# A row attention kernel on one core: the odd column's order laid out anew

## The chip, the cores and the metric

One core of one Trainium2 chip. The metric is device time in microseconds (us) of one launch; the kernel before took 4246.94 us (median of three runs, 4246.87 to 4248.51).

## The reference

x is 1 x 256 x 256 x 256 (row s, column i, channel c), float32. Group norm over 32 groups of channels, then a layer norm with weights, give m_norm; then, for every column i on its own, attention over its 256 rows with 8 heads of 32 channels:

```python
q, k, v = heads(m_norm @ wq.T), heads(m_norm @ wk.T), heads(m_norm @ wv.T)   # masked by msa_mask
gate = sigmoid(heads(m_norm @ wg.T + bg))
logits = einsum('bihqd,bihkd->bihqk', q, k) / sqrt(32)        # masked pairs: -1e9
o = einsum('bihqk,bihkd->bihqd', softmax(logits), v) * gate
x = x + transpose(o @ wo.T + bo)
```

## The kernel before

256 columns are worked in 128 pairs; `body` (one for each engine, lines 290, 408, 483, 682 and 893) handles the even column 2p and then the odd column 2p+1 of pair p, and `over_pairs` (line 196) runs it as two written-out pairs, a loop over two pairs each time, and four written-out pairs at the end. The engines run their own lists in order and meet through semaphores; nothing plans the order but these hand-written lists.

What one column needs, in the program's names:

- **z** (the normalised x) is made by GpSimd (POOL) for the pair p+2 or p+3: `scale_x` (line 345, the multiply at line 350), `shift_x` (356), then, after VectorE's row statistics (`row_statistics`, 598), `make_z` (362). TensorE transposes it (`zt`, lines 776 to 781); ScalarE and VectorE drain it as a high and a low part (438, 630).
- **Projections** q, k, v, g for pair p+1 or p+2 are `run_job` calls on TensorE (767 to 812): six matmuls of 512 columns for q, k and g, twelve of 256 for v and out. They use two PSUM banks in turn (`BANK`), and each job waits until the bank's last content is drained.
- **stack_q** and **stack_k** (239, 247) are DMAs on SyncE's queue (SP) that copy the drained q and k into the heads' stacks, three parts for each of four blocks g of heads: 12 DMAs each. `stack_k` is called in two portions around `load_rsum`.
- **SM units** (`run_sm`, 823): four units of four matmuls for the scores of which VectorE takes the maxima (`maxes`, 611). Unit u waits for the maxima of the unit before it, and in an even column for the stack's DMAs.
- **The shift**: TensorE transposes the maxima (`run_shift`, 814), VectorE splits them (`split_shift`, 617), ScalarE's queue sends them into the q stack (`send_shift`, 456).
- **ST units** (`run_st`, 841): the scores again, key by query, with the shift as a row; ScalarE exponentiates them (`exps`, 448). The first waits for the shift's DMAs.
- **PV** (`run_weighted`, 854), the **row sums**: POOL adds the probabilities in pairs (`add_keys`, 394), TensorE sums (`run_sums`, 869), VectorE inverts (`reciprocal`, 652), ScalarE's queue stores to DRAM (`store_rsum`, 463), and SP loads them back spread out (`load_rsum`, 259), behind a wait for that store.
- **Output**: VectorE's `gate` (658), POOL's `normalise` (382) and `og_lo`, ScalarE's `og_hi`, the out job, and VectorE's addition to the residual tile xb. SP loads xb (`load_residual`, 232), POOL adds bo to it (`add_bo`, 376), SP stores it two pairs later.

SP's list in one pair is: store the output of p-2; stack_k blocks 0 and 1 of pair p+1; load_rsum of the odd column 2p-1; stack_k blocks 2 and 3; load the residual xb; load_rsum of the even column 2p; wait until `scale_x` of pair p+3 is done, load x for p+4; wait until q of pair p+2 is drained (line 308), load its mask; stack_q of p+2. SP's waits are in order: what stands behind one waits too.

POOL's list in one pair is: make_z; add_keys of the even column twice; normalise and og_lo of the odd column before; add_bo; add_keys(odd, 0); scale_x; add_keys(odd, 1); shift_x; normalise and og_lo of the even column.

In the odd column TensorE ran ST0, SM0, both z transposes, ST1, SM1, out, SM2, ST2, q0, SM3, ST3, q1, shift, k0, PV, sums, k1. VectorE's q drain (line 634) of the second half stands behind `split_shift`, both before and after the change.

Of the kernel before, what the change touches and what calls it, by code (L numbers as in the profile page):

```python
# [32 lines left out]
def build_msa(nc, x, mask, ln_w, ln_b, wq, wk, wv, wg, bg, wo, bo, out):  # L33
# [23 lines left out]
    with ctx:  # L57
# [67 lines left out]
        zt = [sb("zt_hi", [P, NC, 2 * S], F32R), sb("zt_lo", [P, NC, 2 * S], F32R)]  # L125
# [83 lines left out]
        def _(sp):  # L209
# [80 lines left out]
            def body(pair, half, par, first, left):  # L290
                if not (isinstance(pair, int) and pair < 2):
                    store_out(pair - 2, par)
                if left >= 1:
                    stack_k(pair + 1, 1 - par, (0, 1))
                if not first:
                    load_rsum(2 * pair - 1, 1)
                if left >= 1:
                    stack_k(pair + 1, 1 - par, (2, 3))

                sp.wait_ge(s_stored[par], 16 * half + 1)  # L300
                load_residual(pair, half, par)
                load_rsum(2 * pair, 0)
                if left >= 4:
                    sp.wait_ge(s_affine, 2 * pair + 7)
                    load_x(pair + 4)
                if left >= 2:

                    sp.wait_ge(s_drained["q"], 2 * pair + 6)
                    load_mask(pair + 2, par)
                    stack_q(pair + 2, par)  # L310
# [121 lines left out]
        def _(act):  # L432
# [30 lines left out]
            def store_rsum(c, b):  # L463
                act.wait_ge(s_rsum, c + 1)
                act.dma_start(rsum_rows[b], rsum[:, :]).then_inc(s_rsum_stored, 16)
# [17 lines left out]
            def body(pair, half, par, first, left):  # L483
                c = 2 * pair
# [13 lines left out]
                    og_hi(c - 1, 1)  # L498

                c = 2 * pair + 1  # L500
                exps(c, 0)
                if left >= 2:
                    drain_hi("zt", 0, pair + 2, par)
                exps(c, 1)
                if left >= 2:
                    drain_hi("zt", 1, pair + 2, par)
                store_rsum(c - 1, 0)
                exps(c, 2)
                if left >= 2:
                    drain_hi("q", 0, pair + 2, par)  # L510
                exps(c, 3)
                if left >= 2:
                    drain_hi("q", 1, pair + 2, par)
                if left >= 1:
                    send_shift(c + 1, 0, 1 - par)
                if left >= 2:
                    drain_hi("k", 0, pair + 2, par)
                og_hi(c - 1, 0)
                if left >= 2:
                    drain_hi("k", 1, pair + 2, par)  # L520
# [6 lines left out]
        def _(dve):  # L527
# [154 lines left out]
            def body(pair, half, par, first, left):  # L682
                c = 2 * pair
# [17 lines left out]

                c = 2 * pair + 1
                reciprocal(c - 1)
                if left >= 1:
                    maxes(c + 1, 0)
                if left >= 2:
                    drain("zt", 0, pair + 2, par)
                if left >= 1:
                    maxes(c + 1, 1)
                if left >= 2:  # L710
                    drain("zt", 1, pair + 2, par)
                if not first:
                    drain("out", 1, pair - 1, 1 - par)
                if left >= 1:
                    maxes(c + 1, 2)
                gate(c - 1, 0, pair, par)
                if left >= 1:
                    maxes(c + 1, 3)
                if left >= 2:
                    drain("q", 0, pair + 2, par)  # L720
                if left >= 1:
                    split_shift(c + 1)
                if left >= 2:
                    drain("q", 1, pair + 2, par)
                if left >= 2:
                    drain("k", 0, pair + 2, par)
                if left >= 3:
                    row_statistics(pair + 3)
# [9 lines left out]
        def _(pe):  # L738
# [84 lines left out]
            def run_sm(c, col, half, par, unit):  # L823
# [2 lines left out]
                    pe.wait_ge(s_max, 4 * c + unit)  # L826
                if col == 0:

                    for g in ((0,), (1,), (2, 3), ())[unit]:
                        pe.wait_ge(s_stack[par][g], 96 * (half + 1))  # L830
                    if unit == 0:
                        pe.wait_ge(s_mask_row[par], 16 * (half + 1))
# [54 lines left out]
            for unit in range(4):  # L887
                run_sm(0, 0, 0, 0, unit)
# [4 lines left out]
            def body(pair, half, par, first, left):  # L893
                c = 2 * pair
# [10 lines left out]

                c = 2 * pair + 1
                next_half = half if par == 0 else half + 1
                run_st(c, 1, par, 0)
                if left >= 1:
                    run_sm(c + 1, 0, next_half, 1 - par, 0)  # L910
                if left >= 2:
                    run_job("zt", 0, pair, 2, par)
                    run_job("zt", 1, pair, 2, par)
                run_st(c, 1, par, 1)
                if left >= 1:
                    run_sm(c + 1, 0, next_half, 1 - par, 1)
                if not first:
                    run_job("out", 1, pair, -1, par)
                for unit in (2, 3):
                    if left >= 1:  # L920
                        run_sm(c + 1, 0, next_half, 1 - par, unit)
                    run_st(c, 1, par, unit)
                    if left >= 2:
                        run_job("q", unit - 2, pair, 2, par)
                if left >= 1:
                    run_shift(c + 1)
                if left >= 2:
                    run_job("k", 0, pair, 2, par)
                run_weighted(c, 1, pair, par)
                run_sums(c, left >= 1)  # L930
                if left >= 2:
# [31 lines left out]
```

## Time and profile before

| | us |
|---|---|
| median of the runs (4246.87 to 4248.51) | 4246.94 |
| the profiled execution's own time | 4254.26 |
| its span | 4252.5 |
| PE busy (matmul) | 3860.5 (91%) |
| PE weight load busy | 3217.0 (76%) |
| DVE (VectorE) busy | 3117.6 (73%) |
| ACT (ScalarE) busy | 1822.0 (43%) |
| POOL (GpSimd) busy | 3406.5 (80%) |

The first 300 us or so are the statistics of the group norm; from then on the slices of the span look alike to the end. PE is TensorE's matmul, PEld its weight load, SPq and ACTq the DMA-issuing queues of SyncE and ScalarE. A matmul's row shows a modelled end, with a tail that overlaps the next one, so stages of TensorE are measured here from start to start.

### The profile page before, as it was taken

To read this page: it belongs to the slowest core of one execution; us is meant where nothing else is said; L and a number is where in the kernel's file an instruction comes from. 1 tells how busy PE (TensorE), PEld (TensorE's weight loads), DVE (VectorE), ACT (ScalarE), POOL (GpSimd) and SP (SyncE) were. 2 spreads that over 40 slices of the span, in tenths; PEclk is the share of its full clock that TensorE was granted. 3 is DMA by queue.
4 is the path that set the end of the run, shared out by engine and by line. 5 is a ranking of instruction groups with operands and counts; after the bars stand their busy time and mean duration, and the time that the engine had idled before them with its cause. 6 is when DMAs were issued, how large, how long until landed. Compare 5 with 4: busy or idle time off the path is not lost.

```text
span 4252.5 us, 104616 instructions
## 1 busy us (share of the span) xinstructions
PE 3860.5 (91%) x36896; PEld 3217.0 (76%) x36896; DVE 3117.6 (73%) x5327; ACT 1822.0 (43%) x2305; POOL 3406.5 (80%) x1937
## 2 busy tenths in 40 slices
PE   0039999999999999999999999999999999999997
PEld 0037888888888888888888888888888888888886
DVE  7946777777777777777777777777777777777775
ACT  0014444444444444444444444444444444444443
POOL 0037888888888888888888888888888888888886
PEclk6569999999999999999999999999999999999998
DMA  7826666666666666667666666666666666666664
GB/s 302 353 68 162 169 184 170 182 170 182 175 177 180 173 182 171 185 168 185 167 185 169 185 169 181 176 178 179 173 182 172 186 169 185 169 184 170 185 165 123
DMA packets 439286, 764.39 MB, mean 180 GB/s; under 512 B 69452, under 2 KB 108492, under 8 KB 437196
## 3 DMA queue, kind: packets, MB, share of 16 engines
q1 hardware_dynamic: 394200, 742.98, 63.2%
q10 hardware_dynamic: 45056, 21.00, 1.8%
q8 instruction: 19, 0.31, 0.0%
q14 instruction: 11, 0.09, 0.0%
HBM read 272.70 MB, written 84.16 MB: 84 GB/s over the span
## 4 chain that ended last, share of the span: by engine, by line
PE 28%; SPq 19%; issue 16%; POOL 14%; DMA 12%; DVE 9%; ACTq 1%; ACT 1%; POOLq 0%; DVEq 0%
SPq L244 11%; PE psum L788 9%; SPq L252 6%; PE psum L836 6%; PE psum L849 5%; DMA rsum_all<-rsum_rows 5%; DMA qs<-shift 4%; POOL key_sums L399 4%; POOL xn L356 3%; PE psum L809 3%; PE psum L799 2%; POOL og L387 2%; POOL og_lo L391 2%; DMA xs<-in_x_dram 2%; POOL xn L350 2%
## 5 line engine op out<-in xcount | busy, mean ns | idle before, releaser
L614 DVE TENSOR_REDUCE neg_max<-psum 128x4 f32<-128x1024 f32 x1024 | 1251.1, 1222 | 150.6 <-PE psum L836 131.5
L453 ACT ACTIVATE probs<-psum 128x1024 f32<-128x1024 f32 x1024 | 1048.3, 1024 | 677.6 <-PE psum L849 676.6
L399 POOL TENSOR_TENSOR key_sums<-probs 128x1024 f32<-128x1024 f32 x512 | 1220.7, 2394 | 24.9 <-ACT probs L453 22.3
L836 PE MATMUL psum<-ks,qs 97*128 97x256 f32 x4096 | 697.6, 293 | 68.0 <-DVE neg_max L614 59.5
L849 PE MATMUL psum<-qs,ks 99*128 99x256 f32 x4096 | 682.2, 289 | 40.7 <-DMA qs<-shift 34.8
L836 PEld LDWEIGHTS psum<-ks,qs 97*128 97x128 f32 x4096 | 576.1, 190 | 162.1 <-DVE neg_max L614 125.2
L849 PEld LDWEIGHTS psum<-qs,ks 99*128 99x128 f32 x4096 | 560.2, 190 | 87.8 <-DMA qs<-shift 61.6
L469 ACT ACTIVATE og_hi<-og 128x512 fp32r<-128x512 f32 x256 | 161.7, 632 | 1031.5 <-POOL og L387 1031.5
L864 PE MATMUL psum<-probs,v 128*32 128x256 f32 x8192 | 496.8, 383 | 1.2 <-issue 1.2
L379 POOL TENSOR_TENSOR xb<-xb,bo_row 128x1024 f32<-128x1024 f32 x128 | 307.6, 2403 | 224.1 <-DMA xb<-in_x_dram 224.1
L391 POOL TENSOR_TENSOR og_lo<-og,og_hi 128x512 fp32r<-128x512 f32 x256 | 327.7, 1280 | 189.9 <-ACT og_hi L469 189.9
L656 DVE RECIPROCAL rsum<-psum 128x128 f32<-128x128 f32 x256 | 244.1, 953 | 247.1 <-PE psum L879 247.1
L387 POOL TENSOR_TENSOR og<-og_raw,rsum_all 128x512 f32<-128x512 f32 x256 | 329.6, 1287 | 89.8 <-DMA rsum_all<-rsum_rows 84.8
L601 DVE BATCH_NORM_STATS2 row_stats<-xn 128x6 f32<-128x256 f32 x512 | 180.0, 414 | 286.5 <-POOL xn L356 286.5
L864 PEld LDWEIGHTS psum<-probs,v 128*32 128x32 f32 x8192 | 240.2, 110 | 198.0 <-issue 49.4
L350 POOL TENSOR_TENSOR xn<-xt,gn_scale_row 128x1024 f32<-128x1024 f32 x128 | 307.0, 2398 | 32.6 <-PE psum L780 31.3
L809 PE MATMUL psum<-w_hi_o,og_hi 128*128 128x256 f32 x1024 | 312.5, 305 | 8.6 <-POOL og_lo L391 7.5
L356 POOL TENSOR_TENSOR xn<-xn,gn_shift_row 128x1024 f32<-128x1024 f32 x128 | 305.4, 2386 | 0.2
L799 PE MATMUL psum<-w_lo_v,zt_hi 128*128 128x256 f32 x1024 | 290.0, 283 | 0.0
L799 PE MATMUL psum<-w_hi_v,zt_lo 128*128 128x256 f32 x1024 | 289.3, 283 | 0.0
L799 PE MATMUL psum<-w_hi_v,zt_hi 128*128 128x256 f32 x1024 | 288.3, 282 | 0.1
L634 DVE SCALAR_TENSOR_TENSOR stage_k<-psum,bias_k,stage_k 128x512 fp32r<-128x512 f32 x256 | 191.2, 747 | 131.9 <-ACT stage_k L440 131.9
(127 smaller groups left out, 8112.1 us busy)
## 6 DMA issues: line engine op xcount, KB each, us to landing
qs<-stage_q SPq DMA_DIRECT2D x1536, 128.0 KB, 2.4
ks<-stage_k SPq DMA_DIRECT2D x1536, 128.0 KB, 3.0
xs<-in_x_dram SPq DMA_DIRECT2D x16, 4096.0 KB, 12.3
xt<-in_x_dram SPq DMA_DIRECT2D x128, 512.0 KB, 4.1
xb<-in_x_dram SPq DMA_DIRECT2D x128, 512.0 KB, 3.6
rsum_all<-rsum_rows SPq DMA_DIRECT2D x256, 256.0 KB, 3.0
out_dram<-xb SPq DMA_DIRECT2D x128, 512.0 KB, 2.9
rsum_rows<-rsum ACTq DMA_DIRECT2D x256, 64.0 KB, 2.3
```

Of the source, the lines that this page charges most:

```text
L244: sp.dma_start(dst.bitcast(F32), stage["q", part][32 * g:32 * g + 32, :, :].bitcast(F32))\
L356: nc.gpsimd.tensor_tensor(xn[:, :, :], xn[:, :, :], shifts, ALU.add).then_inc(s_affine, 1)
L387: nc.gpsimd.tensor_tensor(og[:, :, :], og_raw[:, :, :], rsum_all[:, b], ALU.mult).then_inc(s_og, 1)
L391: nc.gpsimd.tensor_tensor(ogt[b][1][:, :, :], og[:, :, :], ogt[b][0][:, :, :].bitcast(F32), ALU.subtract)\
L399: nc.gpsimd.tensor_tensor(key_sums[:, m, :, :], probs[:, m, 0, :, :], probs[:, m, 1, :, :], ALU.add)\
L453: nc.scalar.activation(probs[:, unit // 2, unit % 2, :, :].rearrange("p g q -> p (g q)"), st_psum.rearrange("p b n -> p (b n)"), ACT.Exp). ...
L614: nc.vector.tensor_reduce(dst, sm_psum.rearrange("p h (q k) -> p h q k", q=NQ), X, ALU.max, negate=True)\
L799: last = nc.tensor.matmul(ps[:, q * HD:(q + 1) * HD], lhs, w[:, c, :], start=(n == 0), stop=(n == 5))
L809: last = nc.tensor.matmul(ps[:, q * C:(q + 1) * C], ogt[number][a][:, m, q * P:(q + 1) * P], w[:, m, :], start=(n == 0), stop=(n == 5))
L836: last = nc.tensor.matmul(sm_psum[:, h, q * S:(q + 1) * S], qs[par][0:ROWS_MAX, head, col * S + q * P:col * S + (q + 1) * P], ks[par][0:RO ...
L849: last = nc.tensor.matmul(st_psum[:, g // 2, (g % 2) * S:(g % 2 + 1) * S], ks[par][0:ROWS_ALL, 4 * m + g, col * S + k * P:col * S + (k + 1 ...
L864: last = nc.tensor.matmul(o_psum[32 * g:32 * g + 32, m * S:(m + 1) * S], vt[par][:, col, k, h:h + HEAD_DIM], probs[:, m, k, g, :], start=( ...
```

## The change

Nothing is added or removed in number: the instructions of one pair are the same, in another order. On TensorE the z transposes go to the head of the odd column, right behind the even column's PV and sums; the out job and q0 and q1 each go one place forward against the score units; k0 goes ahead of the maxima's transposes, which now stand right before PV. VectorE's and ScalarE's lists follow (the gate goes behind the fourth maxima, z's drains ahead of the maxima and the exponentials). On SP, load_rsum of the odd column now stands behind one block of stack_k and not two, and SM unit 1 waits for blocks 1, 2 and 3 together.

```diff
--- before.py
+++ after.py
@@ -291,11 +291,11 @@
                 if not (isinstance(pair, int) and pair < 2):
                     store_out(pair - 2, par)
                 if left >= 1:
-                    stack_k(pair + 1, 1 - par, (0, 1))
+                    stack_k(pair + 1, 1 - par, (0,))
                 if not first:
                     load_rsum(2 * pair - 1, 1)
                 if left >= 1:
-                    stack_k(pair + 1, 1 - par, (2, 3))
+                    stack_k(pair + 1, 1 - par, (1, 2, 3))
 
                 sp.wait_ge(s_stored[par], 16 * half + 1)
                 load_residual(pair, half, par)
@@ -498,23 +498,23 @@
                     og_hi(c - 1, 1)
 
                 c = 2 * pair + 1
+                if left >= 2:
+                    drain_hi("zt", 0, pair + 2, par)
                 exps(c, 0)
-                if left >= 2:
-                    drain_hi("zt", 0, pair + 2, par)
-                exps(c, 1)
                 if left >= 2:
                     drain_hi("zt", 1, pair + 2, par)
                 store_rsum(c - 1, 0)
+                exps(c, 1)
+                if left >= 2:
+                    drain_hi("q", 0, pair + 2, par)
                 exps(c, 2)
                 if left >= 2:
-                    drain_hi("q", 0, pair + 2, par)
+                    drain_hi("q", 1, pair + 2, par)
                 exps(c, 3)
                 if left >= 2:
-                    drain_hi("q", 1, pair + 2, par)
+                    drain_hi("k", 0, pair + 2, par)
                 if left >= 1:
                     send_shift(c + 1, 0, 1 - par)
-                if left >= 2:
-                    drain_hi("k", 0, pair + 2, par)
                 og_hi(c - 1, 0)
                 if left >= 2:
                     drain_hi("k", 1, pair + 2, par)
@@ -701,28 +701,27 @@
 
                 c = 2 * pair + 1
                 reciprocal(c - 1)
+                if left >= 2:
+                    drain("zt", 0, pair + 2, par)
                 if left >= 1:
                     maxes(c + 1, 0)
                 if left >= 2:
-                    drain("zt", 0, pair + 2, par)
+                    drain("zt", 1, pair + 2, par)
                 if left >= 1:
                     maxes(c + 1, 1)
-                if left >= 2:
-                    drain("zt", 1, pair + 2, par)
                 if not first:
                     drain("out", 1, pair - 1, 1 - par)
                 if left >= 1:
                     maxes(c + 1, 2)
+                if left >= 2:
+                    drain("q", 0, pair + 2, par)
+                if left >= 1:
+                    maxes(c + 1, 3)
                 gate(c - 1, 0, pair, par)
                 if left >= 1:
-                    maxes(c + 1, 3)
-                if left >= 2:
-                    drain("q", 0, pair + 2, par)
-                if left >= 1:
                     split_shift(c + 1)
                 if left >= 2:
                     drain("q", 1, pair + 2, par)
-                if left >= 2:
                     drain("k", 0, pair + 2, par)
                 if left >= 3:
                     row_statistics(pair + 3)
@@ -826,7 +825,7 @@
                     pe.wait_ge(s_max, 4 * c + unit)
                 if col == 0:
 
-                    for g in ((0,), (1,), (2, 3), ())[unit]:
+                    for g in ((0,), (1, 2, 3), (), ())[unit]:
                         pe.wait_ge(s_stack[par][g], 96 * (half + 1))
                     if unit == 0:
                         pe.wait_ge(s_mask_row[par], 16 * (half + 1))
@@ -905,27 +904,31 @@
 
                 c = 2 * pair + 1
                 next_half = half if par == 0 else half + 1
-                run_st(c, 1, par, 0)
-                if left >= 1:
-                    run_sm(c + 1, 0, next_half, 1 - par, 0)
                 if left >= 2:
                     run_job("zt", 0, pair, 2, par)
                     run_job("zt", 1, pair, 2, par)
-                run_st(c, 1, par, 1)
-                if left >= 1:
-                    run_sm(c + 1, 0, next_half, 1 - par, 1)
+                run_st(c, 1, par, 0)
+                if left >= 1:
+                    run_sm(c + 1, 0, next_half, 1 - par, 0)
                 if not first:
                     run_job("out", 1, pair, -1, par)
-                for unit in (2, 3):
-                    if left >= 1:
-                        run_sm(c + 1, 0, next_half, 1 - par, unit)
-                    run_st(c, 1, par, unit)
-                    if left >= 2:
-                        run_job("q", unit - 2, pair, 2, par)
+                run_st(c, 1, par, 1)
+                if left >= 1:
+                    run_sm(c + 1, 0, next_half, 1 - par, 1)
+                if left >= 2:
+                    run_job("q", 0, pair, 2, par)
+                if left >= 1:
+                    run_sm(c + 1, 0, next_half, 1 - par, 2)
+                run_st(c, 1, par, 2)
+                if left >= 2:
+                    run_job("q", 1, pair, 2, par)
+                if left >= 1:
+                    run_sm(c + 1, 0, next_half, 1 - par, 3)
+                run_st(c, 1, par, 3)
+                if left >= 2:
+                    run_job("k", 0, pair, 2, par)
                 if left >= 1:
                     run_shift(c + 1)
-                if left >= 2:
-                    run_job("k", 0, pair, 2, par)
                 run_weighted(c, 1, pair, par)
                 run_sums(c, left >= 1)
                 if left >= 2:
```

## Rows read from the trace of the kernel before

**Rows 1.** The page, first part: busy time of each engine, its share, and instructions.

```profile
PE 3860.5 (91%) x36896; PEld 3217.0 (76%) x36896; DVE 3117.6 (73%) x5327; ACT 1822.0 (43%) x2305; POOL 3406.5 (80%) x1937
```

**Rows 2.** Line 233, SP's loads of xb, 350 to 4050 us: count, first and last start.

```profile
L233 SPq DMA_DIRECT2D xb<-in_x_dram x121: 393/428/593, 359.5 to 4040.4; - x121
```

**Rows 3.** Timeline of SP's queue: start us, us, line, operation, count.

```profile
2013.60 0.59 SPq L264 DMA_DIRECT2D rsum_all<-rsum_rows  x1
...
2030.74 0.76 SPq L257 DMA_DIRECT2D ks<-mask_rows  x1
2031.61 7.71 SPq L244 DMA_DIRECT2D qs<-stage_q  x12
...
2040.58 4.03 SPq L252 DMA_DIRECT2D ks<-stage_k  x6
2044.74 0.58 SPq L264 DMA_DIRECT2D rsum_all<-rsum_rows  x1
...
2049.80 0.39 SPq L233 DMA_DIRECT2D xb<-in_x_dram  x1
2053.90 0.56 SPq L264 DMA_DIRECT2D rsum_all<-rsum_rows  x1
```

**Rows 4.** Timeline of POOL: residual add and two scale_x.

```profile
2053.56 2.41 POOL L379 TENSOR_TENSOR xb<-xb,bo_row 128x1024 f32<-128x1024 f32 x1 [2.24 <-DMA xb<-in_x_dram]
...
2058.27 2.40 POOL L350 TENSOR_TENSOR xn<-xt,gn_scale_row 128x1024 f32<-128x1024 f32 x1
...
2088.25 2.41 POOL L350 TENSOR_TENSOR xn<-xt,gn_scale_row 128x1024 f32<-128x1024 f32 x1
```

**Rows 5.** Timeline of DVE: the drain of q's second half, two pairs apart.

```profile
2029.82 0.73 DVE L634 SCALAR_TENSOR_TENSOR stage_q<-psum,bias_q,stage_q 128x512 fp32r<-128x512 f32 x1
...
2091.51 0.73 DVE L634 SCALAR_TENSOR_TENSOR stage_q<-psum,bias_q,stage_q 128x512 fp32r<-128x512 f32 x1
```

**Rows 6.** Timeline of PE: second SM unit (three pairs), then PV, ST0, shift.

```profile
2006.85 0.74 PE L836 MATMUL psum<-ks,qs 97*128 97x256 f32 x4 [0.66 <-DVE neg_max L614]
...
2037.07 0.74 PE L836 MATMUL psum<-ks,qs 97*128 97x256 f32 x4
...
2068.37 0.74 PE L836 MATMUL psum<-ks,qs 97*128 97x256 f32 x4 [0.66 <-DVE neg_max L614]
...
2077.28 1.93 PE L864 MATMUL psum<-probs,v 128*32 128x256 f32 x32
...
2080.65 0.73 PE L849 MATMUL psum<-qs,ks 99*128 99x256 f32 x4 [0.57 <-DMA qs<-shift]
...
2090.21 0.38 PE L820 MATMUL psum<-ident,neg_max 128*8 128x128 f32 x2
```

**Rows 7.** Timeline of PE: a six-matmul job, first matmul and what follows it.

```profile
2010.29 0.39 PE L788 MATMUL psum<-zt_hi,w_hi_g 128*128 128x512 f32 x1
...
2011.69 0.64 PE L836 MATMUL psum<-ks,qs 97*128 97x256 f32 x4
```

**Rows 8.** Timeline of ScalarE's queue: stores of the inverted sums (odd, odd, even).

```profile
2010.07 0.36 ACTq L465 DMA_DIRECT2D rsum_rows<-rsum  x1
...
2040.30 0.34 ACTq L465 DMA_DIRECT2D rsum_rows<-rsum  x1
...
2051.82 0.34 ACTq L465 DMA_DIRECT2D rsum_rows<-rsum  x1
```

**Rows 9.** Line 465, window 2040 to 2041 us: that odd store to landing.

```profile
DMA to landing us min/median/max: 2.9/2.9/2.9
```

**Rows 10.** Line 465, window 2051 to 2052.5 us: that even store to landing.

```profile
DMA to landing us min/median/max: 2.1/2.1/2.1
```

**Rows 11.** Who waited for whom, 300 to 4100 us: us in total, times, longest.

```profile
POOL og L387 <- DMA rsum_all<-rsum_rows: 80.2, 100, 1.7
...
PE psum L849 <- DMA qs<-shift: 33.2, 78, 2.5
```

**Rows 12.** One stretch (z transposes): us, busy of PE, PEld, DVE, ACT, POOL, granted clock, DMA, GB/s.

```profile
2020.00:2021.00 1.00, 1.00 (x11) 0.92 (x9) 0.78 (x1) 1.00 (x2) 0.49 (x1) 1.00 0.95 365
```

More of the change, by code:

```diff
@@ L500, in body @@
                 c = 2 * pair + 1
-                exps(c, 0)
                 if left >= 2:
                     drain_hi("zt", 0, pair + 2, par)
-                exps(c, 1)
+                exps(c, 0)
                 if left >= 2:
@@ L715, in body @@
                     maxes(c + 1, 2)
-                gate(c - 1, 0, pair, par)
+                if left >= 2:
+                    drain("q", 0, pair + 2, par)
                 if left >= 1:
                     maxes(c + 1, 3)
-                if left >= 2:
-                    drain("q", 0, pair + 2, par)
+                gate(c - 1, 0, pair, par)
                 if left >= 1:
@@ L907, in body @@
                 next_half = half if par == 0 else half + 1
+                if left >= 2:
+                    run_job("zt", 0, pair, 2, par)
+                    run_job("zt", 1, pair, 2, par)
                 run_st(c, 1, par, 0)
@@ L910, in body @@
                     run_sm(c + 1, 0, next_half, 1 - par, 0)
-                if left >= 2:
-                    run_job("zt", 0, pair, 2, par)
-                    run_job("zt", 1, pair, 2, par)
+                if not first:
+                    run_job("out", 1, pair, -1, par)
                 run_st(c, 1, par, 1)
@@ L916, in body @@
                     run_sm(c + 1, 0, next_half, 1 - par, 1)
-                if not first:
-                    run_job("out", 1, pair, -1, par)
-                for unit in (2, 3):
-                    if left >= 1:
-                        run_sm(c + 1, 0, next_half, 1 - par, unit)
-                    run_st(c, 1, par, unit)
-                    if left >= 2:
-                        run_job("q", unit - 2, pair, 2, par)
+                if left >= 2:
[10 more added lines that the diff above has]
+                    run_job("k", 0, pair, 2, par)
                 if left >= 1:
                     run_shift(c + 1)
-                if left >= 2:
-                    run_job("k", 0, pair, 2, par)
                 run_weighted(c, 1, pair, par)
```

## The prediction

> **What bounds the kernel now.** I read the page first. TensorE is busy 91% by matmuls and 76% by weight loads, POOL 80% [rows 1]; nobody is full, so the bound is a chain through several engines, and I looked for it by following one kind of event from pair to pair. The period of a pair comes from SP's loads of xb: 121 loads, the first at 359.5 us and the last at 4040.4 us, so 3680.9 / 120 = 30.67 us a pair [rows 2].
>
> In the timelines I call X the start of the second SM unit of the even column on TensorE. At 2006.85 and 2068.37 us it was released by VectorE's maxima [rows 6]; these stand behind the row statistics, and those behind POOL's shift_x. So X hangs on POOL, and POOL on SP. From one pair, forward: SP's mask load at 2030.74, 12 DMAs of stack_q from 2031.61, 6 of stack_k in 4.03 us from 2040.58, the load of the odd column's sums at 2044.74, 6 more of stack_k, the residual's load at 2049.80 [rows 3]. POOL waits 2.24 us for that residual and starts add_bo at 2053.56, 3.76 us after the issue; scale_x ends at 58.27 + 2.40 = 2060.67, 7.11 us later [rows 4]; X follows at 2068.37, 7.70 us later [rows 6]. Three loops close over this stretch.
>
> Loop A, SP and POOL alone: the end of scale_x lets SP load x, then mask, stack_q and the rest up to xb, then add_bo and the next scale_x. In the pair from 2060.67 to 88.25 + 2.41 = 2090.66 it took 29.99 us [rows 4]. The pair before took longer, because q's drain came later than scale_x (the next loop). I put loop A at 30.0 to 30.4 us a pair, 30.3 as the mean.
>
> Loop B, two pairs long: the second half of q is drained at 29.82 + 0.73 = 2030.55 us [rows 5], and SP, whose mask load stands behind that wait, issues it 0.19 later [rows 3]. The mask leads to xb after 19.06, to add_bo after 3.76, to scale_x's end after 7.11, to X after 7.70; X to the even PV at 2077.28 takes 8.91, PV and sums to ST0 at 2080.65 take 3.37, ST0 to the shift's transposes at 2090.21 9.56 [rows 6], and from there to the end of the q drain at 91.51 + 0.73 = 2092.24 2.03 [rows 5]. The sum is 61.69 us for two pairs, 30.85 a pair, by its slower specimen; the mean period is 30.67, so I take loop B as 30.6 and as what sets the pace now.
>
> Loop C: X leads to the store of the odd column's inverted sums (2040.30 - 2037.07 = 3.23 us) [rows 6, 8]; SP's load of these sums must wait for the store to land; then stack_k, xb, add_bo, scale_x and X again, in one pair. Today it has slack: SP reaches the load 4.44 us after the store's issue, at 2044.74 [rows 3, 8], and that store took 2.9 us to land [rows 9].
>
> **The change part by part.**
>
> z's transposes ahead of ST0. ST0 waited 0.57 us for the shift's DMA at 2080.65 [rows 6], 33.2 us over about 123 pairs, 0.27 a pair [rows 11]. The transposes need only z, made long before, and take about the wait and more, so the wait goes: 0.3 us off PV-to-transposes. Without that cover ST0 would wait as before.
>
> The order of out, units and q. Between ST0 and the shift stood 9.56 us [rows 6]. The same work from the first z transpose on, without the weight-load restarts after two waits, comes to less: by how much no row shows directly. At least nothing; at most the 0.6 us that the waits in it can hold. I take 0.2, since out still waits for z's first half to be drained and SM2 now comes only one job after SM1, so both restart.
>
> k0 ahead of the shift. A six-matmul job takes 11.69 - 10.29 = 1.40 us [rows 7]. It used to lie between shift and PV, beside VectorE's work; now it lies before the shift, and the q drain stays 2.03 us behind the shift's transposes, as it stands behind the split on VectorE. Queued behind that drain: SP's mask load and all of stack_q, then everything of SP's next pair. So loop B grows by 1.40 - 0.2 - 0.3 = 0.9 us in two pairs: 30.67 + 0.45 = 31.1 us a pair (bounds 1.40 - 0.6 - 0.3 = 0.5 and 1.40: 30.9 to 31.4). The shift's DMAs towards the next even column lose that 1.4 us of cover too, but PV, sums, k1 and SM0 still lie between, as much as the even column has today.
>
> Gate behind the fourth maxima: PV of the odd column waits for it, by my laying out at most 0.2 us, after the shift, so outside loops B and C.
>
> SP. One block (three DMAs) of stack_k stands ahead of the sums' load in place of two, three blocks behind it. At 4.03 / 6 = 0.67 us each that puts the load 2.0 us earlier and lengthens load-to-xb by 2.0. While the load's wait does not bite, the sum is zero. But it now bites. SP reached the load 4.44 us after the store in this pair and 13.60 - 10.07 = 3.53 after it in the pair before [rows 3, 8]; 2.0 less is 2.4 and 1.5, against 2.9 for the landing. SP then stands still with three blocks, the mask, stack_q and above all xb behind it. Loop C closes: the pair from X = 2037.07 to 2068.37 took 31.30; put 2.9 in place of 4.44 and add 2.0, and it is 31.8. The pair before, from 2006.85, took 30.22; with 2.9 for 3.53, plus 2.0, it is 31.6 [rows 6, 8, 9]. A store of an even column landed in 2.1 us with fewer stack DMAs about [rows 10], and SP issued the load 53.90 - 51.82 = 2.08 us after it, so at once on landing [rows 3, 8]. At 2.1 loop C would be 31.0 and 30.8, below loop B. The odd store is nearest to the odd rows: the output's store and stack DMAs are still issued beside it, only three fewer. I take 2.8 us: loop C is 31.6 us a pair.
>
> The earlier sums' load also helps POOL's normalise, which waited 80.2 us for it in all, 0.65 a pair [rows 11]; but POOL reaches add_bo and waits there for xb anyway (2.24 us in rows 4), so this is worth nothing.
>
> SM1's wait for blocks 1 to 3: their last DMA would be issued about X + 12.0 (3.2 + 2.8 + 6.0) and, if it lands like xb in 3.76 us, be there at X + 15.8; TensorE comes to SM1 at about X + 15.6. It costs 0.2 us of loop B, which has 0.5 to spare. Nothing.
>
> **Sum.** The longest loop sets the pace: 31.6 - 30.67 = 0.93 us a pair, for some 122 pairs: +113 us. Start, statistics and end stay. The profiled execution (4254.26 us, 7.3 over the median) would come to about 4368, the median to 4246.94 + 113 = 4360 us.
>
> **Rivals.**
>
> 1. The store lands sooner as SP pauses, and only loop B acts: 31.1 us a pair, 4246.94 + 0.43 x 122 = 4299 us. For it: the even store's 2.1 us. Against: the output's store is issued about 1 us ahead of it.
>
> 2. Faster: q's drain is no limit once TensorE has lost its waits, and loop A decides. Its place is SP's wait for q; price 30.3 - 30.67 = -0.37 x 122: 4202 us. It decides if q is drained no later than about 0.7 us behind scale_x's end and the sums are landed when SP arrives, within 1.5 to 2.4 us of the store. For it: the fast pair's 29.99 [rows 4]. Against: k0's 1.40 is larger than all that TensorE gets back.
>
> 3. The busiest engine decides: by occupancy that is POOL, its gap of 0.65 a pair before normalise goes, and 0.65 x 122 gives 4168 us. Against: the next gap on POOL, before add_bo, grows by as much. The Trainium skill's Perfetto Trace Analysis, Identifying the Most-Contended Engine, says to take the engine with the highest occupancy and optimize it first; by that rule this rival would be the forecast.
>
> 4. Clock: PV, sums and transposes now follow one another, and the granted clock falls from 2.4 to 1.2 GHz over the transposes. They hold about 0.9 us; doubled and on loop B that is 31.5, and loop C still rules: 4360. If the fall reached q's jobs too, 3 us more a pair: some 4700. Against: 1.00 was granted through the transposes, 0.8 us after a wait of TensorE [rows 6, 12]. The Trainium skill's TensorE: Matmul & The Clock Gate, Part 4, says that transposes do not count as busy for the clock in the same way; the trace here shows no fall at their present place.
>
> 5. No difference: the loops are padded elsewhere and the order is indifferent: 4247.
>
> **How the numbers follow.** Loop C 0.60; loop B alone 0.20; clock with a real fall 0.01; some other new wait, slower by over 150 us, 0.05; loop A 0.06; the busiest engine 0.03; no difference 0.05. A measurement of this kernel can tell about 0.2% (8.5 us) from no change. Faster 0.09, same 0.05, slower 0.86. The range holds loops B and C with their bounds: at the low end loop B at 30.95 (+34 us), 4281; at the high end loop C with a landing of 3.0 and a little jitter, 31.9 (+150), 4397. That leaves out the faster cases, the clock and the other waits, 0.15 to 0.2.
>
> **What would show it.** The period of SP's xb loads at 31.6. SP's load of the odd sums at once on the landing of the store, some 2.8 us behind its issue and in wait (loop C); in rival 1 the wait is near nothing and the mask's load follows the q drain by 0.19 us in every pair. ST0 without a wait for the shift. X released by VectorE's maxima in nearly every pair, after a TensorE wait of about 2 us (0.66 now, in half the pairs). POOL's wait for xb larger. I am wrong if the period falls under 30.67, or if SP's load of the odd sums never waits.

## The result and the profile after

Changed kernel: 4377.93 us median (4375.88 to 4379.93), beside 4247.73 (4246.87 to 4253.01) for the kernel before on the same chip: its time over that of before, with a 95% interval, is 1.0304 [1.0289, 1.032], 130 us slower; 4360 was forecast. All ratios below are of this kind, against runs of the kernel before made beside them. The profiled executions differ by 4374.0 - 4252.5 = 121.5 us. The first part of the page after has nearly the same busy times as [rows 1]; only the span around them grew:

```profile
PE 3838.4 (88%) x36896; PEld 3202.4 (73%) x36896; DVE 3125.8 (71%) x5327; ACT 1841.1 (42%) x2305; POOL 3400.7 (78%) x1937
```

SP's loads of xb, 350 to 4200 us:

```profile
L233 SPq DMA_DIRECT2D xb<-in_x_dram x122: 393/420/592, 357.6 to 4188.8; - x122
```

(4188.8 - 357.6) / 121 = 31.66 us a pair against 30.67 [rows 2]: 1.0 us in each of some 122 pairs is the whole difference. The mean granted clock of TensorE was 0.966 in both, so the clock has no part in it.

Where it is: SP's queue in the timeline after (start us, us, line, operation, count), beside [rows 3].

```profile
2017.80 0.76 SPq L257 DMA_DIRECT2D ks<-mask_rows  x1
2018.67 7.71 SPq L244 DMA_DIRECT2D qs<-stage_q  x12
2027.07 0.42 SPq L237 DMA_DIRECT2D out_dram<-xb  x1
2027.63 2.06 SPq L252 DMA_DIRECT2D ks<-stage_k  x3
2030.91 0.58 SPq L264 DMA_DIRECT2D rsum_all<-rsum_rows  x1
2031.54 6.02 SPq L252 DMA_DIRECT2D ks<-stage_k  x9
2037.84 0.39 SPq L233 DMA_DIRECT2D xb<-in_x_dram  x1
...
2049.52 0.75 SPq L257 DMA_DIRECT2D ks<-mask_rows  x1
```

The store that SP waits for, in ScalarE's queue, and the landing of that one store:

```profile
2027.93 0.35 ACTq L465 DMA_DIRECT2D rsum_rows<-rsum  x1
```

```profile
DMA to landing us min/median/max: 3.0/3.0/3.0
```

SP has issued its one block at 2027.63 + 2.06 = 2029.69 and stands until 2030.91, 2.98 us behind the store. In [rows 3, 8] it came by itself after 4.44. Behind it nine DMAs now stand ahead of xb, and xb is issued 37.84 - 30.91 = 6.93 us after the load. POOL, beside [rows 4]:

```profile
2041.55 2.41 POOL L379 TENSOR_TENSOR xb<-xb,bo_row 128x1024 f32<-128x1024 f32 x1 [3.77 <-DMA xb<-in_x_dram]
...
2046.28 2.39 POOL L350 TENSOR_TENSOR xn<-xt,gn_scale_row 128x1024 f32<-128x1024 f32 x1
```

TensorE, beside [rows 6] (lines are one lower): X twice, with PV, z's transposes, ST0, the shift's transposes and the odd sums between. X is the second SM unit in the even column's part of the list, which works the odd column's scores. The SM1 that waits for stack_k's blocks is another one, in the odd column's part; here it starts at 2040.48.

```profile
2024.71 0.74 PE L835 MATMUL psum<-ks,qs 97*128 97x256 f32 x4 [1.03 <-DVE neg_max L614]
...
2033.62 1.93 PE L863 MATMUL psum<-probs,v 128*32 128x256 f32 x32
...
2036.36 1.09 PE L779 MATMUL psum<-ident,xn 128*128 128x128 f32 x8
2037.21 0.72 PE L848 MATMUL psum<-qs,ks 99*128 99x256 f32 x4
...
2047.24 0.38 PE L819 MATMUL psum<-ident,neg_max 128*8 128x128 f32 x2
...
2051.05 0.64 PE L878 MATMUL psum<-key_sums,pick 128*32 128x128 f32 x16 [1.13 <-POOL key_sums L399]
...
2056.37 0.74 PE L835 MATMUL psum<-ks,qs 97*128 97x256 f32 x4 [0.68 <-DVE neg_max L614]
```

Loop C round once: X at 2024.71 to the store 3.22, to SP's load 2.98, to xb 6.93, to add_bo 3.71, to scale_x's end (46.28 + 2.39) 7.12, to the next X 7.70: 31.66, the period. The waits after, 300 to 4200 us:

```profile
POOL xb L379 <- DMA xb<-in_x_dram: 422.7, 123, 5.1
...
PE psum L878 <- POOL key_sums L399: 119.1, 121, 2.8
PE psum L835 <- DVE neg_max L614: 104.9, 122, 2.0
...
PE psum L848 <- DMA qs<-shift: 0.3, 1, 0.3
```

ST0's 33.2 us for the shift [rows 11] are gone, and of normalise's 80.2 us for the sums 5.1 are left. TensorE waits instead for key sums (119.1 us; 4.8 before) and for maxima (104.9; 52.5 before), which both come late because POOL is late.

**Terms of all kernels.** Means over about 100 to 118 pairs of the timelines, in us, measured between the starts named (PV is the even column's; "drain" the end of q's second drain). e5, e6 and e8 are left out, as their order of xb and load is another:

| kernel | period | PV to shift | drain to mask | mask to sums' load | load to xb | xb to add_bo | store to load |
|---|---|---|---|---|---|---|---|
| before | 30.67 | 12.65 | 0.36 | 13.81 | 4.89 | 3.67 | 3.87 |
| after | 31.64 | 13.59 | 0.27 | 12.97 | 6.75 | 3.77 | 2.91 |
| e1 | 31.64 | 14.55 | 0.19 | 13.80 | 4.87 | 3.86 | 4.62 |
| e2 | 31.42 | 12.34 | 1.19 | 12.98 | 6.74 | 3.66 | 2.80 |
| e3 | 31.57 | 13.20 | 0.46 | 13.01 | 6.76 | 3.78 | 2.82 |
| e4 | 31.28 | 13.77 | 0.19 | 13.82 | 4.94 | 3.77 | 4.25 |
| e9 | 32.73 | 12.36 | 2.43 | 12.18 | 8.80 | 3.72 | 1.98 |
| e10 | 30.29 | 12.76 | 0.20 | 13.81 | 2.92 | 4.82 | 4.26 |
| e11 | 32.07 | 15.31 | 0.19 | 11.82 | 4.98 | 4.63 | 2.98 |
| e12 | 31.01 | 13.32 | 0.22 | 13.82 | 4.88 | 3.73 | 4.08 |
| e13 | 30.67 | 13.60 | 0.19 | 12.04 | 4.89 | 4.65 | 2.88 |

Waits are inside these terms, so both loops, summed with everything in them, give the period in every kernel. What tells which one sets the pace is slack: a drain-to-mask above 0.19 (SP comes late for other reasons) or a wait inside mask-to-load is slack of loop B, a store-to-load above the store's landing is slack of loop C. Both loops run through X: where TensorE doesn't wait for the maxima there, both have slack, and TensorE's own list sets the pace.

### The profile page after: what moved, and what is told of

It reads as the page before. It is cut to its first block, busy times and chain, and to the rows that moved or that the text cites. A ratio compares the mean times of both kernels' runs of the same rounds, so it can differ in the third digit from the quotient of the medians.

```text
span 4374.0 us, 104616 instructions
## 1 busy us (share of the span) xinstructions
PE 3838.4 (88%) x36896; PEld 3202.4 (73%) x36896; DVE 3125.8 (71%) x5327; ACT 1841.1 (42%) x2305; POOL 3400.7 (78%) x1937
## 4 chain that ended last, share of the span: by engine, by line
POOL 49%; issue 39%; DVE 3%; DMA 3%; PE 2%; ACT 2%; POOLq 1%; SPq 1%; DVEq 0%; ACTq 0%
POOL key_sums L399 17%; POOL og L387 7%; POOL xn L356 7%; POOL og_lo L391 6%; POOL xn L370 5%; POOL xn L350 3%; POOL row_rstd L366 3%; DMA xs<-in_x_dram 2%; ACT og_hi L469 2%; DVE gn_stats L570 1%; PE psum L787 1%; POOL row_rstd L364 1%; POOLq L396 0%; PE psum L835 0%; DVE neg_max L614 0%
## 5 line engine op out<-in xcount | busy, mean ns | idle before, releaser
L835 PE MATMUL psum<-ks,qs 97*128 97x256 f32 x4096 | 685.5, 290 | 124.0 <-DVE neg_max L614 114.2
L835 PEld LDWEIGHTS psum<-ks,qs 97*128 97x128 f32 x4096 | 586.2, 190 | 233.7 <-DVE neg_max L614 187.1
L848 PE MATMUL psum<-qs,ks 99*128 99x256 f32 x4096 | 667.9, 285 | 4.7 <-ACT probs L453 2.9
L878 PE MATMUL psum<-key_sums,pick 128*32 128x128 f32 x8192 | 296.5, 274 | 123.4 <-POOL key_sums L399 123.4
L878 PEld LDWEIGHTS psum<-key_sums,pick 128*32 128x32 f32 x8192 | 226.8, 110 | 201.4 <-POOL key_sums L399 156.7
```

The source lines that it names most:

```text
L835: last = nc.tensor.matmul(sm_psum[:, h, q * S:(q + 1) * S], qs[par][0:ROWS_MAX, head, col * S + q * P:col * S + (q + 1) * P], ks[par][0:RO ...
L848: last = nc.tensor.matmul(st_psum[:, g // 2, (g % 2) * S:(g % 2 + 1) * S], ks[par][0:ROWS_ALL, 4 * m + g, col * S + k * P:col * S + (k + 1 ...
L878: last = nc.tensor.matmul(sum_psum[32 * g:32 * g + 32, :], pick[:, 2 * m + q, :], key_sums[:, m, g, q * P:(q + 1) * P], start=(m == 0 and ...
```

## Experiments

**Undoing the two halves of the change.** e1 gives SP its old order around the sums' load and keeps the rest; e2 is the kernel before with SP's new order alone; e3 puts k0 behind the shift again; e4 is e1 and e3 together.

```diff
e1, on the changed kernel (e2 is the reverse, on the kernel before)
-                    stack_k(pair + 1, 1 - par, (0,))
+                    stack_k(pair + 1, 1 - par, (0, 1))
...
-                    stack_k(pair + 1, 1 - par, (1, 2, 3))
+                    stack_k(pair + 1, 1 - par, (2, 3))
e3, on the changed kernel (drain_hi and send_shift of ScalarE change places too)
-                if left >= 2:
-                    run_job("k", 0, pair, 2, par)
                 if left >= 1:
                     run_shift(c + 1)
+                if left >= 2:
+                    run_job("k", 0, pair, 2, par)
```

> The kernel after, with only SP's list put back: two blocks of stack_k ahead of the load of the odd column's inverted sums, two behind it. Theory (loop C, SP standing still at that load, costs the larger part of the change's time): SP reaches the load some 2 us later and no longer waits; what is left is loop B, 31.1 us a pair, so about 4300 us (4285 to 4315), about 78 us under the kernel after and 1.2% over the kernel before. Rival (TensorE's order alone costs the time, and SP's place of the load is indifferent): 4378 us. Rival (SP's place costs all of it and the new TensorE order is free or better): 4248 us or less.

> The kernel before, with only SP's list changed: one block of stack_k ahead of the load of the odd column's inverted sums, three behind it. Theory (loop C does not run through TensorE's order of the odd column, so it closes in the old order as well): 31.6 to 31.7 us a pair, 4360 to 4380 us, nearly the whole of the change's loss from two numbers in one list. Rival (the loss needs the late q drain): 4248 to 4300 us.

> The kernel after, with only k0 put behind the maxima's transposes again (TensorE's list, and ScalarE's drain of k0 behind send_shift); SP's list stays as in the kernel after. Theory (loop C sets the pace whatever TensorE's order is): the q drain comes 1.4 us earlier, SP takes that time as a longer wait at the load of the sums, and the time stays at 4370 to 4380 us. Rival (the late q drain, loop B, sets the pace): about 0.7 us a pair less, 4290 us.

> Both at once: SP's list of the kernel before, and k0 behind the maxima's transposes, with the rest of the new order (z's transposes first, out and q one place forward). Theory: loops B and C are both open again; loop B is (62.2 - 1.4) / 2 = 30.4 us a pair and loop A 30.3, so 30.4 to 30.5 and 4215 to 4235 us, 0.3 to 0.7% under the kernel before. Rival (the new order of the rest is itself slower, or without effect): 4248 us or more.

Measured: e1 4387.16 us, 1.0323 [1.0306, 1.034]; e2 4346.26, 1.0225 [1.0208, 1.0242]; e3 4363.28, 1.0264 [1.0247, 1.0281]; e4 4336.69, 1.0199 [1.0182, 1.0216].

e2 shows loop C by itself: with TensorE's old order, SP's new order alone costs 2.25%. In its row of the table the store lands in 2.80, the nine DMAs follow, the drain waits 1.0 us for SP; C is 3.23 + 2.80 + 6.74 + 3.66 + 7.11 + 7.87 = 31.41. The time is 14 us under the expected range, as landing and xb to add_bo are 0.1 us shorter each than in the changed kernel. Its wait for the shift, 300 to 4100 us, is gone too, though its transposes stand where they stood before:

```profile
PE psum L849 <- DMA qs<-shift: 3.1, 8, 1.4
```

e1 came out against the theory: loop C has slack (4.62), and the kernel is as slow as the changed one. Its waits, 300 to 4200 us, and the out job in the odd column:

```profile
POOL og L387 <- DMA rsum_all<-rsum_rows: 162.6, 121, 2.4
...
PE psum L808 <- POOL og_lo L391: 122.0, 119, 1.8
```

```profile
2036.12 1.09 PE L779 MATMUL psum<-ident,xn 128*128 128x128 f32 x8
2036.97 0.72 PE L848 MATMUL psum<-qs,ks 99*128 99x256 f32 x4
2038.89 0.39 PE L808 MATMUL psum<-w_hi_o,og_hi 128*128 128x256 f32 x1 [0.72 <-POOL og_lo L391]
```

The out job, now one place further forward, needs og_lo, which needs the sums that SP loads. og_lo ended 2.97 us behind z's first transpose (1.59 in the changed kernel), and PV to shift grew by 0.96, to 14.55. Loop B then has no slack left: drain to mask 0.19 in every pair, (0.19 + 18.67 + 3.86 + 7.12 + 7.94 + 8.91 + 14.55 + 2.03) / 2 = 31.64. So the new order of TensorE and the early load belong together: neither half alone is harmless, and their costs (95 us for e2, 136 for e1) don't add, as only the longer loop counts.

e3 takes k0 out from ahead of the shift again: PV to shift falls by only 0.39, not by 1.40. (The time, 4363, is 7 us under the expected range; the store lands 0.1 us sooner than in the changed kernel, 2.82 for 2.91.) TensorE's timeline of e3, and that wait over 300 to 4200 us:

```profile
2012.03 0.38 PE L819 MATMUL psum<-ident,neg_max 128*8 128x128 f32 x2 [0.84 <-DVE neg_max L614]
```

```profile
PE psum L819 <- DVE neg_max L614: 103.7, 123, 0.8
```

Without k0 the shift waits 0.84 us for the fourth maxima, since SM3 now stands behind q1: k0 covers that wait. e4 shows the same two waits together (0.62 us a pair for og_lo, 0.84 for the maxima); its 4215 to 4235 was expected from 1.40 as k0's price and from an out job without a wait.

**How many blocks ahead of the load.** e9 is the kernel before with all four blocks behind the sums' load.

```diff
-                if left >= 1:
-                    stack_k(pair + 1, 1 - par, (0, 1))
                 if not first:
                     load_rsum(2 * pair - 1, 1)
                 if left >= 1:
-                    stack_k(pair + 1, 1 - par, (2, 3))
+                    stack_k(pair + 1, 1 - par, (0, 1, 2, 3))
```

> The kernel before, with no block of stack_k ahead of the load of the odd sums and four behind it: the suspected cost doubled. Theory (loop C: store issue + landing + load to xb + 18.6): one block more behind the wait adds 2.0 us to the 31.4 us of one block ahead: 33.4 us a pair, about 4580 us (4530 to 4600). Rival (what one block ahead costs is something else, for example contention): no more than 4400 us.

Measured 4509.56 us, 1.0597 [1.058, 1.0615]: loop C again. SP's queue and the store:

```profile
2019.78 0.42 SPq L237 DMA_DIRECT2D out_dram<-xb  x1
2022.84 0.60 SPq L264 DMA_DIRECT2D rsum_all<-rsum_rows  x1
2023.58 7.81 SPq L252 DMA_DIRECT2D ks<-stage_k  x12
2031.67 0.39 SPq L233 DMA_DIRECT2D xb<-in_x_dram  x1
```

```profile
2020.76 0.34 ACTq L463 DMA_DIRECT2D rsum_rows<-rsum  x1
```

Load to xb is 4.89, 6.74 and 8.80 with two, three and four blocks behind, 2.0 a block. The store lands in 1.98 with no block of stack_k issued beside it and in 2.80 with one (e2), which is why the time came out 20 us under the 4530. One block more behind the load costs 0.75 and 1.31 us a pair, not 0 and not 2: first the old slack of 1.0 is used up, then the faster landing gives 0.8 back.

**xb ahead of the sums' load.** If xb's place on SP sets the pace, an earlier place should gain. e5 does it in the kernel before, e6 in e1, e8 in the changed kernel.

```diff
                     stack_k(pair + 1, 1 - par, (0, 1))
+                sp.wait_ge(s_stored[par], 16 * half + 1)
+                load_residual(pair, half, par)
                 if not first:
                     load_rsum(2 * pair - 1, 1)
                 if left >= 1:
                     stack_k(pair + 1, 1 - par, (2, 3))
-
-                sp.wait_ge(s_stored[par], 16 * half + 1)
-                load_residual(pair, half, par)
```

> The kernel before, with the residual's load (and its wait for the output's store) moved forward on SP's queue, behind the first two blocks of stack_k: it is issued some 4.5 us earlier. Theory (SP's chain up to xb and then POOL's add_bo is in every loop that sets the pace): loops A and B lose 4.5 us and open; the next bound is TensorE's own list, 30.1 to 30.2 us a pair, so about 4185 us (4175 to 4210), 1 to 1.7% under the kernel before. Rival (xb is hidden, another wait decides): 4240 to 4250 us.

> The first experiment's kernel (new TensorE order, SP's list of before) with the residual's load moved forward in the same way. Theory (in that kernel the loop runs from the late load of the odd sums over og_lo, the out job and the q drain, and on over SP's chain to xb): cutting xb out of the chain opens that loop too; 30.2 to 30.6 us a pair, 4190 to 4240 us, where it was 4387. Rival (the out job's wait for og_lo costs its time on TensorE by itself, 0.9 us a pair, whatever xb does): 4300 us or more.

> The kernel after, with the residual's load moved forward on SP's queue, behind the one block of stack_k and ahead of the load of the odd sums. Theory: SP still stands still at the load of the odd sums, but xb no longer stands behind it, so loops B and C open; the next bound is the chain fourth exponentials of the odd column, key sums, shift_x, row statistics, maxima, X, 30.2 to 30.3 us a pair: 4190 to 4220 us. Rival (the standstill costs time by itself, through stack_k and stack_q): 4300 us or more.

Measured: e5 4754.98 us, 1.1184 [1.116, 1.1208]; e6 4943.81, 1.1619 [1.1591, 1.1648]; e8 4568.27, 1.0728 [1.0708, 1.0748]. All three were expected to be faster. e5's queues of SP and ScalarE, then POOL and TensorE behind them:

```profile
2015.10 0.44 SPq L233 DMA_DIRECT2D xb<-in_x_dram  x1
2015.66 0.59 SPq L264 DMA_DIRECT2D rsum_all<-rsum_rows  x1
```

```profile
2015.71 1.34 ACTq L460 DMA_DIRECT2D qs<-shift  x2
```

```profile
2022.23 1.27 POOL L386 TENSOR_TENSOR og<-og_raw,rsum_all 128x512 f32<-128x512 f32 x1 [4.99 <-DMA rsum_all<-rsum_rows]
```

```profile
2022.84 1.22 PE L848 MATMUL psum<-qs,ks 99*128 99x256 f32 x4 [3.56 <-DMA qs<-shift]
```

xb's load of 512 KB goes out 0.6 us ahead of the two 8 KB DMAs of the shift and of the 256 KB of the sums, and these land late: POOL waits 4.99 us for the sums, ST0 3.56 for the shift. So it is in every pair (300 to 4500 us):

```profile
POOL og L386 <- DMA rsum_all<-rsum_rows: 569.6, 119, 6.6
...
PE psum L848 <- DMA qs<-shift: 385.8, 121, 5.1
```

As the theory has it, add_bo no longer waits for xb in any pair; but PV to shift is 17.2 us where it was 12.65, and the period 34.5. xb came earlier, and the small DMAs behind it paid. The Trainium skill's DMA: Bandwidth & Descriptors, Issuing engines are not separate DMA queues, says that DMAs of different issuers run on the same 16 engines and interleave; the shift's DMAs, issued by ScalarE and slowed by SP's, agree.

In e8 SP no longer stands still at the load of the sums (it issues it 4.12 us behind the store, which lands in 1.82), so the standstill, e8's rival, is not what costs there. The out job waits 1.35 us a pair for og_lo, and the period is 33.15; in e6 it waits 2.01, and the period is 36.0.

**xb behind the shift's DMAs.** e10 is the kernel before with xb loaded between blocks 2 and 3; e11 is the same in the changed kernel; e13 is e11 with the SM units' waits as before.

```diff
e10 (e11: the same with blocks (1, 2) ahead of xb)
-                    stack_k(pair + 1, 1 - par, (2, 3))
-
+                    stack_k(pair + 1, 1 - par, (2,))
                 sp.wait_ge(s_stored[par], 16 * half + 1)
                 load_residual(pair, half, par)
+                if left >= 1:
+                    stack_k(pair + 1, 1 - par, (3,))
e13, on e11
-                    for g in ((0,), (1, 2, 3), (), ())[unit]:
+                    for g in ((0,), (1,), (2, 3), ())[unit]:
```

> The kernel before, with the residual's load moved forward by one block of stack_k only: behind block 2, ahead of block 3. Its issue then comes some 2.0 us earlier, but behind the two small DMAs that send the shift, not ahead of them. Theory (in the earlier experiments with an early xb its 0.5 MB stood ahead of the shift's and the sums' DMAs in the shared engines, and that is what cost; behind them it is free): loops A and B shorten by 2.0 us, to 28.4 and 29.6; TensorE's own list is next, 30.1 to 30.3 us a pair: 4180 to 4210 us. Rival (xb delays the shift and the sums' load wherever it is moved): a wait of ST0 for the shift of 1 us or more in each pair, 4300 us or more.

> The kernel after, with the residual's load moved forward by one block of stack_k in the same way. Theory: loop C loses 2.0 us (31.6 to 29.6) and loop B 1.0 a pair (31.6 to 30.6): 30.6 to 30.8 us a pair, 4240 to 4270 us, so most of what the change lost is back. Rival (contention of xb with the shift and the sums, or og_lo late for the out job): 4320 us or more.

> The changed kernel with xb loaded between stack_k's third and fourth block, as in e11, and with TensorE's waits for these blocks as in the kernel before: the second SM unit waits for block 1 alone, the third for blocks 2 and 3. Theory: what e11 lost was the one joint wait. Without it loop C is 3.23 + 3.0 + 5.0 + 4.7 + 7.1 + 7.9 = 30.9 us a pair, and loop B (0.19 + 16.8 + 4.7 + 7.1 + 7.9 + 8.9 + 2.74 + 10.85 + 2.03) / 2 = 30.6; the mean period 30.9 to 31.1, the time 4265 to 4295, and the second SM unit waits for no block. Rival: the third unit takes over the wait for block 3, since in the new order it comes only one q job later; then the period stays above 31.5 and the time above 4350.

Measured: e10 4206.34 us, 0.9897 [0.9879, 0.9916], faster than both kernels; e11 4422.96, 1.04 [1.0382, 1.0417]; e13 4249.92, 1.0 [0.9991, 1.001].

In e10 load to xb is 1.97 shorter, and xb to add_bo 1.15 longer. Loop B, with its waits, comes to 30.28, the period; but TensorE now waits for the maxima in 29 pairs only, so in most pairs its own list sets the pace, as was expected. That wait in the kernel before, e10 and e13, 300 to 4100 us:

```profile
PE psum L836 <- DVE neg_max L614: 52.5, 88, 2.0
```

```profile
PE psum L838 <- DVE neg_max L616: 12.1, 29, 2.0
```

```profile
PE psum L837 <- DVE neg_max L616: 103.0, 124, 2.0
```

e11's waits show what held it, and e13's that it is gone (whole span):

```profile
PE psum L837 <- DMA ks<-stage_k: 177.9, 128, 4.7
```

```profile
PE psum L837 <- DMA ks<-stage_k: 12.4, 7, 4.7
```

SM1 of the changed kernel waits for blocks 1, 2 and 3 together, and block 3 now stood behind xb. With the waits apart the period falls from 32.07 to 30.67, a little under the 30.9 expected (the time is 15 us under its range): loop C has half a microsecond of slack, as the store lands in 2.33 on average and not in 3.0, and loop B is at the 30.6 it was put at. e13 has TensorE's new order and the early load of the sums and costs nothing against the kernel before; but e10, with the old order and the same place for xb, is 1.0% faster. So the new order in itself still loses some 0.38 us a pair, and the table has it in one place: PV to shift is 13.60 in e13 and 12.76 in e10, 0.42 a pair in loop B.

**z's transposes alone.** e12 is the kernel before with only z's transposes, and their drains, ahead of ST0.

```diff
+                if left >= 2:
+                    run_job("zt", 0, pair, 2, par)
+                    run_job("zt", 1, pair, 2, par)
                 run_st(c, 1, par, 0)
                 if left >= 1:
                     run_sm(c + 1, 0, next_half, 1 - par, 0)
-                if left >= 2:
-                    run_job("zt", 0, pair, 2, par)
-                    run_job("zt", 1, pair, 2, par)
                 run_st(c, 1, par, 1)
```

> The kernel before, with only z's transposes moved: on TensorE ahead of ST0, and their drains ahead of the first exponentials and maxima; SP's list and everything else as before. Theory: ST0's wait for the shift goes (0.3 us), but ST1 now has only SM0 between itself and ST0 and waits for the first exponentials, and SM1 for the first maxima (0.8 us together); the q drain comes 0.4 to 0.6 us later, loop B grows by a quarter of a us a pair: 4255 to 4290 us. Rival (the transposes' move is the part that pays): 4210 to 4235 us.

Measured 4295.29 us, 1.0106 [1.0089, 1.0123]. ST0 no longer waits for the shift, but ST1 for the exponentials of ST0, which have lost the transposes as cover:

```profile
2039.06 0.74 PE L849 MATMUL psum<-qs,ks 99*128 99x256 f32 x4 [0.95 <-ACT probs L453]
```

PV to shift is 13.32, 0.67 more than before (the expectation had 0.5 more, and the time is 5 us over its range). The changed kernel fills this place with the out job, and its ST1 does not wait in any of the 112 pairs looked at; e1's late sums take that away again.

## Why the prediction was right, and where it was not

- **The pace.** Loop C at 31.6 us a pair: 31.66 measured. Of its terms the landing was put at 2.8 (2.91), load to xb at two more (1.86 more), the store behind X at 3.23 (3.23). e2 shows the loop without TensorE's new order, e9 with one block more behind the load; in both SP issues the load when the store lands (2.80 and 1.98 us behind it).
- **ST0's wait** for the shift went, as forecast (33.2 us to 0.3). But "without that cover ST0 would wait as before" did not hold: in e2 the transposes give no cover, and 3.1 us are left. SP's new order alone is enough.
- **The sum of loop B** held. PV to shift was to grow by 1.40 - 0.2 - 0.3 = 0.9; it grew by 0.94: k0's 1.40, less 0.22 of TensorE's waits (0.27 a pair in this stretch of the timelines before, 0.05 after), less 0.24 for the rest. But these terms are no prices of single moves. k0 taken out gives back 0.39, as a wait of 0.84 opens (e3); z's transposes moved alone cost 0.67, as ST1's wait opens (e12). e3's expectation and e4's, which took k0's 1.40 as its price, went wrong on this. Without SP's wait (13.81 - 2.0 = 11.8 in place of 12.97 from mask to load) loop B comes to 31.05 us a pair beside the 31.1 forecast, so it had the slack that it was given.
- **Rival 1**, that only loop B acts, fell on SP's wait for the store. Its price of 31.1 us a pair no run shows by itself: e1 takes loop C away, but also the early load, and stays at 4387; the 31.05 above is worked out from the table.
- **"The earlier sums' load is worth nothing"** was wrong for the new order: POOL's normalise feeds the out job, and with the load back in its old place that costs 0.96 us in two pairs (e1). In e2, with the old order, the out job doesn't wait with either place of the load; PV to shift is 0.31 shorter there because ST0's wait is gone.
- **TensorE's wait at X** was to be about 2 us. X is released by the maxima in nearly every pair, as forecast, but waits only 104.9 / 122 = 0.86 us; another 119.1 / 121 = 0.98 is lost in front of it, where the odd sums wait for POOL's key sums. The prediction did not have that wait.
- **The wait for blocks 1 to 3 at SM1** (of the odd column's part) cost nothing in the changed kernel, as said; with block 3 later it was worth 1.4 us a pair (e11 against e13).
- **The other rivals.** Loop A alone set the pace in no kernel here; in the kernel before it had a part, as in 45 of 112 pairs SP reached the mask more than 0.25 us behind the q drain, held by scale_x. The clock stayed at 0.966. (The wait of TensorE ahead of the transposes of [rows 12] is one of 0.41 us at 2018.97, 1.06 us ahead of them, and not one of [rows 6]; the argument stays.) The busiest engine, rival 3, would have made it faster: POOL's share went from 80% to 78% with the same work, at a longer time. The rule of the Trainium skill's Perfetto Trace Analysis that stands beside it in the prediction does not decide here, as the trace before has no full engine and the time follows the order of SP's queue (e10 changes nothing else and gains 1%).
- **The size.** 0.97 us x 122 = 118 us by the table, 113 forecast, 121.5 between the profiled spans, 130 between the medians. The 9 us between the last two are where the profiled executions lie: that of before is 6.5 us over its median (4254.26 for 4247.73), that of the changed kernel 2.0 under (4375.88 for 4377.93).

What stays open: how the 0.38 us a pair between e13 and e10 divides among the moved units. k0 is a part of it (0.39 in two pairs by e3, in the changed kernel); the out job, q0, q1 and the gate were not moved one by one. That xb's load as such delays the smaller DMAs in e5, e6 and e8 is inferred from their order and from the gain of e10; its size was not varied.

## What to carry to other kernels

Where no engine is full, find the loops that close over the pairs through in-order queues, and ask of each changed wait which loop loses its slack; two changes that each lengthen another loop don't add (e1, e2). A load moved forward in a queue only helps if its wait is already over when the queue gets there; else everything behind it pays (e2, e9). A large transfer on the path of the loop may go ahead of others in the queue, but not ahead of small ones that are needed soon: moved forward, xb gained 1% behind the shift's DMAs (e10) and lost 12% ahead of them (e5). An instruction that is moved out of a gap uncovers the wait it stood in (e12), and one that is moved into a gap costs less than its length (e3): look at what it covers before pricing it.

## What the runs showed of the hardware

A 64 KB store of the sums landed in about 2.0 us with no stack DMA issued beside it (e9), and in 2.8 to 2.9 with three (e2, the changed kernel), the output's 512 KB store going out about 1 us ahead of it in all three. The number of stack DMAs alone doesn't fix it: in e11 the store goes out 0.25 us ahead of the output's store, with two stack DMAs beside it on average, and lands in 1.83. That a 512 KB load holds up two 8 KB DMAs issued 0.6 us later on another queue by about 3 us (ST0's wait is 3.56 in e5 and 0.57 in [rows 6]; on average 3.19 and 0.26 a pair) had not been expected.

Nor was the price of the waits in e5. Stretches of e5 (us, busy of PE, PEld, DVE, ACT, POOL, granted clock, DMA share, GB/s):

```profile
2015.00:2019.00 4.00, 4.00 (x77) 3.17 (x76) 1.70 (x4) 0.64 (x1) 2.25 (x1) 1.00 0.97 258
2019.00:2021.00 2.00, 0.28 (x12) 0.01 (x1) 0.96 (x1) 0.00 (x0) 0.00 (x0) 1.00 1.07 252
2021.00:2023.00 2.00, 0.16 (x1) 0.17 (x1) 0.00 (x0) 0.00 (x0) 0.77 (x1) 0.86 0.70 167
2023.00:2025.00 2.00, 2.00 (x10) 2.00 (x11) 0.05 (x1) 1.44 (x2) 1.26 (x2) 0.50 0.04 13
```

TensorE was busy 0.28 and 0.16 us in the two stretches of 2 us, and behind the wait it was granted half the clock, 1.2 GHz, at work that fills it. Over the whole of e5 the mean clock is 0.915, against 0.966 in the kernel before: a wait of 3.6 us on TensorE was paid for a second time in the slower work behind it. From ST0 to the shift TensorE takes 11.2 us on average in e5, and 9.6 in the kernel before.
